# Spectral stage: the modes of the next sample loaded from GpSimd's queue, the statistics of a sample worked out one step later

## The edit

The loads of the modes leave SP's stream and go to GpSimd's. There, modes 0 are issued first of all, modes 1 and 2 after the zero rows, each behind its own wait for `vps_ready`; from then on the modes of sample e + 3 follow the power for sample e (`root`), which is worked out while sample e + 1 runs. TensorE's variances go from behind unit 10 to behind unit 11; VectorE's scales from behind unit 11 to behind unit 12; the weights from behind unit 12 to behind unit 10.

```diff
@@ block.sync
-            def load_modes(e):
-                for h in range(2):
-                    sp.dma_start(UT[:, :, h, :], d["y1"][e, h].rearrange("(a b) v -> b a v", b=C))\
-                      .then_inc(sem["ys_in"], 16)
...
-                    if n == 0 and nxt is not None:
-                        sp.wait_ge(sem["vps_ready"], e * CHUNKS + CHUNKS)
-                        load_modes(nxt)
...
-            load_modes(0)
@@ block.gpsimd
+            for h in range(2):
+                pool.dma_start(UT[:, :, h, :], d["y1"][0, h].rearrange("(a b) v -> b a v", b=C))\
+                    .then_inc(sem["ys_in"], 16)
             pool.memset(half[:], -0.5).then_inc(sem["setup"], 1)
...
-            with pool.Fori(0, B) as e:
+
+            def load_modes(e):
+                after(pool, sem["vps_ready"], e * CHUNKS)
+                for h in range(2):
+                    pool.dma_start(UT[:, :, h, :], d["y1"][e, h].rearrange("(a b) v -> b a v", b=C))\
+                        .then_inc(sem["ys_in"], 16)
+
+            def root(e):
                 pool.wait_ge(sem["root_in"], e + 1)
                 pool.tensor_tensor(st.rs[:], st.var[:], half[:], ALU.pow).then_inc(sem["root_out"], 1)
+
+            load_modes(1)
+            load_modes(2)
+            with pool.Fori(0, B - 3) as e:
+                root(e)
+                load_modes(e + 3)
+            for e in range(B - 3, B):
+                root(e)
@@ block.tensor, body
-                    if prev is not None and n == 10:
+                    if prev is not None and n == 11:
                         pe.wait_ge(sem["st_in"], prev * 2 + 2)
                         st.pe_variance(pe, ST, once, lambda s: s, sem["st_out"])
@@ block.vector, body
-                        if n == 11:
+                        if n == 12:
                             scales(prev)
-                    if n == 12 and nxt is not None:
+                    if n == 10 and nxt is not None:
                         weights(nxt, 1 - par)
```

## The program it belongs to

```
x = x + L0(_gn(x))     # box sums of sizes 2, 4, 8, 16, their logs, a slope per pixel, a batch norm
x = x + L1(_gn(x))     # spectral layer: relu(inverse(R * 32x32 modes) + x @ W.T + b)
x = x + L2(_gn(x))     # 7x7 Gaussian per channel, bias, relu, times 2.25
x = x + L3(_gn(x))     # spectral layer with 64x64 modes
```

## Where the time went without the edit

| what | time |
|---|---|
| median of 3 runs | 8131.88 us (8118.62 to 8132.38) |
| the profiled execution | 8130.66 us |
| its span, first to last instruction | 8129.0 us |
| spectral stage within it | 3503 to about 4892 us |
| PE busy in the span | 6783.0 us (83%) |
| DVE busy in the span | 5619.8 us (69%) |
| ACT busy in the span | 3651.6 us (45%) |
| POOL busy in the span | 321.2 us (4%) |
| mean granted TensorE clock | 0.903 of full speed |

### Profiler output for the unedited kernel

How to read it: one execution, slowest core, us unless ns; L and a number is a source line. 1 busy time by engine, 2 the same in 40 slices (tenths; PEclk the granted TensorE clock), 3 DMA queues, 4 the chain that set the end, 5 groups by cost and what they waited for, 6 DMA issues and landing times. The chain is left out here.

```text
span 8129.0 us, 106295 instructions
## 1 busy us (share of the span) xinstructions
PE 6783.0 (83%) x35680; PEld 4281.1 (53%) x35680; DVE 5619.8 (69%) x10505; ACT 3651.6 (45%) x4902; POOL 321.2 (4%) x242
## 2 busy tenths in 40 slices
PE   5888888888888888668888888999999999636998
PEld 2455444445444545456666664666666565533443
DVE  8998999899999999645555565555555555266665
ACT  4776766676677666512222222343434334201111
POOL 0000000000000000000000000000000000000001
PEclk9998988898899888878898898999999999767999
DMA  1111111111111111364555548676666667399999
GB/s 78 70 70 70 70 70 70 70 70 69 70 70 69 61 58 54 115 191 152 183 160 162 175 160 211 161 181 165 173 173 168 174 164 180 104 317 279 318 332 304
DMA packets 796744, 1176.65 MB, mean 145 GB/s; under 512 B 216690, under 2 KB 698466, under 8 KB 779714
## 3 DMA queue, kind: packets, MB, share of 16 engines
q1 hardware_dynamic: 645058, 921.00, 37.7%
q10 hardware_dynamic: 133120, 140.54, 6.6%
q0 software_dynamic: 18176, 110.11, 3.3%
HBM read 706.59 MB, written 464.91 MB: 144 GB/s over the span
## 5 line engine op out<-in xcount | busy, mean ns | idle before, releaser
L432 PE MATMUL a_PS<-a_H,a_band 128*128 128x448 f32 x5120 | 2230.5, 594 | 396.3 <-DVE a_H L537 317.0
L432 PEld LDWEIGHTS a_PS<-a_H,a_band 128*128 128x128 f32 x5120 | 1046.3, 210 | 1421.8 <-issue 1214.2
L1221 PE MATMUL d_PS<-d_N,d_Bd 128*128 128x504 f32 x3072 | 1374.4, 599 | 85.2 <-ACT d_R L1328 60.1
L361 ACT ACTIVATE a_L<-a_PS,a_eps 128x896 f32<-128x896 f32 x1024 | 1025.1, 1001 | 597.2 <-PE a_PS L432 595.8
L1221 PEld LDWEIGHTS d_PS<-d_N,d_Bd 128*128 128x128 f32 x3072 | 576.8, 193 | 739.3 <-issue 734.4
L1404 DVE TENSOR_TENSOR d_X<-d_R,d_X 128x504 f32<-128x504 f32 x512 | 347.8, 679 | 879.6 <-ACT d_R L1328 876.5
L370 ACT ACTIVATE a_X<-a_L,a_alp 128x224 f32<-128x224 f32 x1024 | 816.2, 797 | 7.4 <-DVE a_L L546 7.4
L1079 DVE SCALAR_TENSOR_TENSOR c_XO<-c_PS,c_XC 128x128 f32<-128x128 f32 x1792 | 471.1, 407 | 363.2 <-PE c_PS L951 362.5
L1328 ACT ACTIVATE d_R<-d_PS,d_b 128x504 f32<-128x504 f32 x512 | 347.3, 681 | 783.2 <-PE d_PS L1221 671.2
L544 DVE TENSOR_TENSOR a_L<-a_L 128x1792 f32<-128x1792 f32 x256 | 517.4, 2021 | 243.3 <-ACT a_L L361 241.7
L1532 DVE TENSOR_TENSOR e_OUT<-e_PS,e_X 112x224 f32<-112x224 f32 x1024 | 429.9, 538 | 266.3 <-PE e_PS L1486 157.2
(11 more groups left out here) (183 smaller groups left out, 7447.3 us busy)
## 6 DMA issues: line engine op xcount, KB each, us to landing
d_X<-tmp_x SPq DMA_DIRECT2D x512, 252.0 KB, 5.0
a_X<-in_x SPq DMA_DIRECT2D x32, 3584.0 KB, 19.1
c_XC<-tmp_x SPq DMA_DIRECT2D x224, 512.0 KB, 3.9
tmp_x<-d_X SPq DMA_DIRECT2D x512, 204.8 KB
tmp_x<-a_X SPq DMA_DIRECT2D x32, 3136.0 KB, 18.3
tmp_x<-c_XO SPq DMA_DIRECT2D x32, 3136.0 KB, 19.3
d_XR<-tmp_x ACTq DMA_DIRECT2D x256, 392.0 KB, 5.6
e_X<-tmp_x SPq DMA_DIRECT2D x128, 784.0 KB, 16.7
```

Source lines behind the costliest of these rows:

```text
L361: act.activation(out, PS[:, b0:b0 + 2, 0:2 * W], ACT.Ln, bias=eps[:, 0:1]).then_inc(sem["ln_done"], 1)
L432: last = pe.matmul(PS[:, 2 * (j % 2) + k, 0:2 * W], band[:, pos, :], Hb[:, u % 2, level, y1:y1 + HALF, :].rearrange("p y c -> p (y c)"), s ...
L1221: last = pe.matmul(PS[:, c % 2, 0:NW], Bd[:, c * 3 + s, :], N2[:, c % 4, :, s:s + NY], start=(s == 0), stop=(s == 2))
```

## Expected

TensorE was taken to bound the spectral stage, with its waits and slowed clock counting. 184 us (modes) + 47 (variances) - 72 (given back) = 159 us off 8130.66 us gave 7972 us, range 7885 to 8050.

## Measured

Change in run time: -1.7%.

The changed kernel takes 7995.42 us (median of 4 runs, 7989.88 to 7999.24); the kernel before, run beside it, 8125.25 us (8115.05 to 8132.38). The ratio is estimated at 0.983, with an interval of 0.982 to 0.985 (the two medians alone give 0.984). The forecast was 7972 us, the range 7885 to 8050.

A forecast was written before the change was run, and what follows sets the result against it.

The forecast's parts named there:

- The waits at the modes: Spectral stage, first column pieces: TensorE's 148.9 us of waits and 35 us of slow clock go, 184 us.
- t + 5.4: POOL's issue of the modes behind the power, 5.4 us after the start t of VectorE's unit 12.
- rival C: POOL writes the modes' transfers too slowly, so the change loses; 8221 us if 8 us later still; chance 0.05.
- The next wait: TensorE's transposes wait for XC, unit 7's load behind the stores, about 5 and 2 us in turn.
- B: The stores overtake the modes, which land about 26 us after their issue; 8109 us; chance 0.10.
- A: The load of unit 7 is no wait, so nothing is given back; 7900 us; chance 0.12.
- D: The variances' move does nothing because TensorE finds another wait in its place; 8019 us; chance 0.07.
- the 72 us given back: Loss at the transposes from waits for unit 7's load and the slow clock after them, 72 us together.
- the prediction's own sign: The prediction is wrong if the stores drain in another time than 26 us.
- 52 were forecast: Transposes of samples 2, 4, ... 14: 5.7 us of wait and 1.7 of clock each, 52 us.
- 184: Gain in us at the first column pieces from modes landing in time, slow clock after the waits included.
- the variances' 47 us: TensorE's variances one unit later no longer wait for the deviations: 14 times 3.34 us, 47 us gained.

The follow-up runs named there:

- e1: Against the changed kernel: only the modes moved to GpSimd's queue; variances, scales and weights left after units 10, 11 and 12; 7998.89 us, ratio 0.982.
- e5: Against the changed kernel: the scales put back behind unit 11, the rest of the change kept; 7955.64 us, ratio 0.978 to the kernel before.
- e8: Against the changed kernel: the stores moved to GpSimd's queue behind the modes, in 28 KB pieces; 7979.97 us, ratio 0.983.
- e3: Full change, but the modes issued on SP's own queue, behind unit 12 and ahead of the stores; 8005.70 us, ratio 0.983.
- e4: Full change, but GpSimd issues the modes only after VectorE's unit 0 of the next sample, as SP did before; 8033.66 us, ratio 0.987.
- e9: Against the changed kernel: the stores on GpSimd's queue, each cut into four, in 7 KB pieces; 7909.30 us, ratio 0.971.
- e6: Against the changed kernel: first row tile's store issued by SP behind unit 12, the second's behind unit 13; 7958.67 us, ratio 0.979.
- e7: Against the changed kernel: first row tile's store behind unit 12 and the scales back behind unit 11; 7927.01 us, ratio 0.975.
- e10: Changed kernel with first tile's store behind unit 12, scales behind unit 11, sample loop written out on TensorE, VectorE, ScalarE and SP; 7896.00 us, ratio 0.969.
- e12: Against the changed kernel: the stores left on SP's queue but each cut into four, in 7 KB pieces; 8003.80 us, ratio 0.982.

## Afterwards

### Why the prediction was right, and where its size was off

The mechanism held, step by step. The waits at the modes went (148.9 us and the clock), and POOL's issue was no hindrance: 1.34 us for both transfers at t + 5.3 (forecast t + 5.4), landing after 2.9 us instead of the 5 assumed, though VectorE's copies ran beside it (3980.26), from which rival C feared a late start. The variances lost their wait; from the transposes at 4042.15 to those at 4047.88 the step takes 5.73 us (5.71 forecast). Unit 13 starts 3.07 us after TensorE has it ready (3.1 forecast) and the stores leave 6.07 us after it (6.15 forecast). The next wait came where it was named, alternating between long and short. Rivals B and C need modes that come late, and A no wait for `XC`: the rows exclude all three. D, in which the variances' move does nothing, names what e1 shows (the change without the statistics' part takes the same time), but not for the reason that D gave: the move wins time (e1 to e5), and the scales' delay, which the forecast has in its 72 us, costs as much within the intervals (e5 to the changed kernel).

What was off is one term, the 72 us given back. In the trace after it is 90 us:

- In the seven even samples the transposes wait 6.47 to 8.28 us, 50.3 us in all (7.19 each, 5.7 forecast). The load of unit 7 released them 27.0 to 28.8 us after the stores' issue, 27.7 on average, not 25.95; that figure was a single instance, near the lower end of the 25.4 to 28.8 us that the 15 samples show now (27.4 on average). By the prediction's own sign, stores that drain in another time than 26 us, this term was wrong.
- The clock behind these waits cost 1.8 to 2.95 us, 16.2 us in all, 2.3 each instead of 1.7. (From 4002.96 to 4019.44 are 16.48 us; less 5.27 for the step and 8.26 of wait, 2.95 are left.) Together 66.5 us where 52 were forecast.
- In the six samples behind the loop's edge the waits are 0.82 to 3.68 us, 13.0 in all, with 3.4 us of clock: 16.3 us, as forecast (16).
- Sample 1: 4.29 us and 2.15 of clock, 6.4 us (3.5 forecast). Sample 15 waits 9.52 us, 4.35 more than before (3.1 forecast): 1.2 us more.

66.5 + 16.3 + 6.4 + 1.2 = 90.4 us, and 184 + 47 - 90 = 141 us, against 142 us measured in the stage. The wait of the even samples is the difference of two long paths (27.7 + 6.1 us for the load, 26.5 us for TensorE), so 1.7 us of error in the one moved the term by a fifth. The time still came within the forecast's own range of 7945 to 8000, which allowed for 1.5 us there.

The reason given for the landing was right only in part. The prediction put the load "behind these stores in SP's queue". That is where it stands, but e8 shows that it lands hardly sooner from a queue without the stores (25.3 to 28.7 us after their issue over 15 samples, 26.4 on average, for 25.4 to 28.8 and 27.4 in the changed kernel): the engines it shares with them were full of larger pieces. That the queue itself brings nothing held for the change (e3), but not in general (e4, e9).

Two things stay open. The cause of e6's idle time of VectorE at the loop's edge was not shown. Its size was taken apart: of 68.6 us the earlier scales, and with them the earlier modes, take away all but 8.8 us (e7), and writing the loop out takes the rest (e10). And of the 18 us between the variances' 47 us and the 29 us between e1 and e5, 12 us are a longer wait for `XC` in e5 (50.7 for 38.7); the rest is within the intervals.

### What to carry to other kernels

When a change takes a wait off the bounding engine, look for a stretch of the trace that already runs without it (here the last sample): it shows the next wait and its size, though a wait that is the difference of two long paths needs more than one instance of each. A small transfer that is needed soon goes ahead of a large one, whichever queue it is in (e3); where it couldn't, another queue helped a transfer of small pieces in part (e4), and the load of unit 7 only with the large transfer cut into smaller pieces as well (e8, e9). A step moved to fill a gap in one engine costs what waits for that engine next: here, leaving the scales where they were would have been worth some 0.5%.

### What the runs showed of the hardware

- Two queues on the same DMA engines took turns packet for packet (72 to 68, and 243 to 241), so the queue with 28 KB pieces moved 2.04 MB while the one with 2 KB pieces moved 0.14 MB.
- GpSimd issued 128 KB in pieces of 256 bytes in 0.67 us, hardly more than 784 KB in large ones.
- On SP's queue the cut stores (e12) took 13.9 us to issue at one place where the uncut ones took 0.96 us, and unit 7's load could only be issued after that; e9's eight took 4.2 to 5.1 us from first to last on GpSimd's.
- The head of a sample behind the loop's jump cost TensorE 1.9 to 3.7 us in the changed kernel, with nothing that it waited for. Written out (e10) these waits are gone. The Trainium skill (Runtime: NRT & Kernel Launch, Instruction fetch mechanics) says that a taken branch to instructions not at hand stalls the engine for their fetch; e10 agrees, but no row shows the fetch itself as the cause.
- In samples 1 to 15 of the changed kernel the transposes took 1.09 us behind waits of 0.8 to 2.1 us for `XC`, 1.33 behind 3.19 us, and 1.96 to 1.97, which is the lower of the two levels of the clock, behind 3.7 to 9.5 us. The length of the wait alone does not decide it: in other runs 1.96 us came behind a wait of 2.06 us (e7), and 1.09 us behind one of 3.69 us at the loop's edge (e9).
